# Rotary swap by transfers inside SBUF, early attention units among the last projections, and a negated row maximum

## The edit

The rotation matrix and its two matmuls per tile go. ScalarE writes the biased tile once; four transfers of 32 partitions swap the halves of each head inside SBUF, and the sign of the rotation is in the sine table. The rotary buffers are three deep instead of two. The score scale 1/8 is applied with the bias of q (and to bq), no longer in the exponential, and the row maximum is written negated by the reduction itself. The order of tiles and units changes: five tiles are projected first, then each of five more projections is followed by the turning of a unit, the scores of the next and the values of the one before. `att_out` moves to another place in SBUF, so weight piece 3 is loaded later; pieces 4 and 5 are split at the start of the expert stage.

```diff
-    c[i[first] + HD // 2, C_ROT + i[first]] = -1.0
-    c[i[~first] - HD // 2, C_ROT + i[~first]] = 1.0
...
+    c[:, C_SIN:C_SIN + N] = np.where(first, -1, 1)[:, None] * np.sin(angle)
...
-        self.ao = at("att_out", 24, [P, NT, HEADS * HD])
+        self.ao = at("att_out", 130, [P, NT, HEADS * HD])
...
-    units = [(t, h, n) for t in range(NT) for n in [4 if t < 2 else 2] for h in range(0, HEADS, n)]
+    units = [(0, 0, 4), (0, 4, 4), (1, 0, 4), (1, 4, 4), (0, 8, 4), (1, 8, 4), (2, 0, 2), (2, 2, 2), (0, 12, 4), (1, 12, 4)]
+    units += [(2, h, 2) for h in range(4, HEADS, 2)] + [(3, h, 2) for h in range(0, HEADS, 2)]
+    EARLY = 5
+    tiles = [("k", 0)] + [("q", c) for c in range(4)] + [("k", 1)] + [("q", c) for c in range(4, QT)]
+    proj_bank = [2, 3, 0, 1, 2] + [PROJ_BANK] * (len(tiles) - EARLY)
...
# sync
+            for j in range(len(tiles)):
+                sp.wait_ge(biased, j + 1)
+                if j >= 3:
+                    sp.wait_ge(summed, j - 2)
+                for a in range(4):
+                    b = a ^ 1
+                    sp.dma_start(m.qs[j % 3][a * 32:(a + 1) * 32, :], m.qb[j % 3][b * 32:(b + 1) * 32, :]).then_inc(swapped[j % 3], 16)
...
# gpsimd
-                pool.tensor_tensor(m.qbl[j % 2][:, :], m.qb[j % 2][:, :], m.qbh[j % 2][:, :].bitcast(F32),
-                                   ALU.subtract).then_inc(biased_lo, 1)
...
-            for n in (1, 2, 3, 0, 4, 5):
+            for n in (1, 2, 0, 3):
...
# tensor
-                pe.matmul(ps[:, ROT_BANK + j % 2, :], m.rot[:, :], m.qbh[j % 2][:, :], start=True, stop=False)
-                pe.matmul(ps[:, ROT_BANK + j % 2, :], m.rot[:, :], m.qbl[j % 2][:, :], start=False, stop=True).then_inc(rotated, 1)
...
+            for u in range(EARLY):
+                project_whole(EARLY + u)
+                if u == 0:
+                    project_v(2)
+                turn(u)
+                if u == 0:
+                    project_v(3)
+                score(u + 1)
+                if u:
+                    value(u - 1)
+            score(EARLY + 1)
+            for u in range(EARLY, AU):
...
# scalar
-                act.activation(m.qbh[j % 2][:, :], ps[:, PROJ_BANK + j % 2, :], ACT.Identity, bias=m.wT[:, col:col + 1]).then_inc(biased_hi, 1)
+                act.activation(m.qb[j % 3][:, :], ps[:, proj_bank[j], :], ACT.Identity, bias=m.wT[:, col:col + 1],
+                               scale=1.0 if kind == "k" else ATT_SCALE).then_inc(biased, 1)
...
+            for u in range(EARLY):
+                bias(EARLY + u)
+                split_hi(EARLY + u - 1)
+                move0(u)
+                exps(u + 1)
...
# vector
-                dve.tensor_tensor(m.qs[b][:, :], ps[:, ROT_BANK + b, :], m.const(C_SIN, N), ALU.mult).then_inc(sined, 1)
+                dve.wait_ge(swapped[b], 64 * (j // 3 + 1))
+                dve.tensor_tensor(m.qs[b][:, :], m.qs[b][:, :], m.const(C_SIN, N), ALU.mult).then_inc(sined, 1)
...
-                dve.tensor_reduce(m.amx[:, slot, 0:n].rearrange("p (b h) -> p b h", b=2), scores, AX, ALU.max).then_inc(maxed, 1)
-                dve.wait_ge(maxed, u + 1)
-                dve.tensor_scalar(m.anb[:, slot, 0:n], m.amx[:, slot, 0:n], -ATT_SCALE, None, ALU.mult).then_inc(bias_made, 1)
+                dve.tensor_reduce(m.anb[:, slot, 0:n].rearrange("p (b h) -> p b h", b=2), scores, AX, ALU.max,
+                                  negate=True).then_inc(bias_made, 1)
...
+            for u in range(EARLY):
+                split_lo(EARLY + u - 1)
+                if u == 0:
+                    values(2)
+                move1(u)
+                if u == 0:
+                    values(3)
+                maxes(u + 1)
+                invert(u)
+                if u:
+                    output(u - 1)
+                rotary(EARLY + u)
...
# expert stage, gpsimd
+            for n in (4, 5):
+                pieces.pool_hi(pool, n, m.const(C_ZERO).to_broadcast([P, D]))
+                pieces.lo(pool, n)
```

More of the change, by code:

```diff
@@ L46 @@
 C_HEAD = P + 2
-C_ROT, C_MASK, C_TRI, C_ONES, C_IOTA = (C_HEAD + k * P for k in range(5))
-C_COS = C_HEAD + 5 * P
+C_MASK, C_TRI, C_ONES, C_IOTA = (C_HEAD + k * P for k in range(4))
+C_COS = C_HEAD + 4 * P
 C_SIN = C_COS + N
@@ L71, in constants @@
     c[:, C_COS:C_COS + N] = np.cos(angle)
-    c[:, C_SIN:C_SIN + N] = np.sin(angle)
+    c[:, C_SIN:C_SIN + N] = np.where(first, -1, 1)[:, None] * np.sin(angle)
     c[:, C_PREF:C_PREF + E] = E - np.arange(E)[None, :]
@@ L115, in __init__ @@
         self.hc = small("hc_bar", [P, DC])
-        self.amx = small("att_max", [P, 4, 4])
         self.anb = small("att_bias", [P, 4, 4])
@@ L185, in __init__ @@
         self.q2 = at("q_hi_lo", 50, [P, HEADS, N], F32R)
[L186 to L191, removed]
+        self.qb = [at(f"q_biased{s}", 82 + 2 * s, [P, N]) for s in range(3)]
+        self.qc = [at(f"q_cos{s}", 88 + 2 * s, [P, N]) for s in range(3)]
+        self.qs = [at(f"q_swapped{s}", 146 + 2 * s, [P, N]) for s in range(3)]
         self.v = at("values", 186, [P, NT, (KV + 1) * HD])
@@ L1008, in self_attention @@
     ln = s.ln2 = Norm(m, sem, "ln2", True, True, [4, 5, 6, 7])
-    projected, biased, rotated, cosed, sined, summed, q_hi, k_hi, split_done = (sem(x) for x in (
-        "projected", "q_biased_made", "q_rotated", "q_cosed", "q_sined", "rotary_made", "q_hi_made", "k_hi_made",
-        "qk_lo_made"))
+    projected, biased, cosed, sined, summed, q_hi, k_hi, split_done = (sem(x) for x in (
+        "projected", "q_biased_made", "q_cosed", "q_sined", "rotary_made", "q_hi_made", "k_hi_made", "qk_lo_made"))
+    swapped = [sem(f"q_swapped{k}") for k in range(3)]
     v_ps, v_made, v_pad = sem("v_projected"), sem("v_made"), sem("v_padded")
-    scored, masked, maxed, bias_made, exped = (sem(x) for x in (
-        "att_scored", "att_masked", "att_maxed", "att_bias_made", "att_exp_made"))
+    scored, masked, bias_made, exped = (sem(x) for x in (
+        "att_scored", "att_masked", "att_bias_made", "att_exp_made"))
     turned, pt0, pt1, valued, inv, out_made = (sem(x) for x in (
@@ L1019, in self_attention @@
     ln.summed_from(xb, wo_done, x2)
-    rot_made, biased_hi, biased_lo = sem("rotation_made"), sem("q_biased_hi_made"), sem("q_biased_lo_made")
+    bq_scaled = sem("bq_scaled")
     wo_loaded, wo_hi, wo_lo = sem("wo_loaded"), sem("wo_hi_made"), sem("wo_lo_made")
-    PROJ_BANK, ROT_BANK, V_BANK = 2, 6, 4
+    PROJ_BANK, V_BANK = 7, 6
     ps = m.ps
     ident = m.const(C_IDENT, P)
-    units = [(t, h, n) for t in range(NT) for n in [4 if t < 2 else 2] for h in range(0, HEADS, n)]
+    units = [(0, 0, 4), (0, 4, 4), (1, 0, 4), (1, 4, 4), (0, 8, 4), (1, 8, 4), (2, 0, 2), (2, 2, 2), (0, 12, 4), (1, 12, 4)]
[3 more added lines that the diff above has]
+    proj_bank = [2, 3, 0, 1, 2] + [PROJ_BANK] * (len(tiles) - EARLY)
     AU = len(units)
@@ L1032, in outputs_through, with value_bank @@
     def outputs_through(t):
-        return sum(unit[0] <= t for unit in units)
+        return max(u for u, unit in enumerate(units) if unit[0] == t) + 1
+    def value_bank(u):
+        return 6 if u <= EARLY else 6 + u % 2
     def head_place(u, k):
@@ L1039, in head_place @@
         return k // (n // 2), k % (n // 2) * (t + 1) * P
-    tiles = [("k", c) for c in range(KV * HD // P)] + [("q", c) for c in range(QT)]
     pieces = s.pieces = Pieces(m, d, sem)
@@ L1050, in _ @@
             sp.dma_start(m.wo[:, :, :], d["Wo"].rearrange("(c p) n -> p c n", p=P)).then_inc(wo_loaded, 16)
+            for j in range(len(tiles)):
[5 more added lines that the diff above has]
+                    sp.dma_start(m.qs[j % 3][a * 32:(a + 1) * 32, :], m.qb[j % 3][b * 32:(b + 1) * 32, :]).then_inc(swapped[j % 3], 16)
             sp.wait_ge(projected, len(tiles))
-            sp.wait_ge(v_ps, NT)
-            for n in (1, 2, 3):
+            for n in (1, 2):
                 pieces.load(sp, n)
@@ L1060, in _ @@
                 pieces.load(sp, n)
+            sp.wait_ge(o_turned, NT)
+            pieces.load(sp, 3)
         @block.gpsimd
@@ L1065, in _ @@
             for j in range(len(tiles)):
-                pool.wait_ge(biased_hi, j + 1)
-                if j >= 2:
-                    pool.wait_ge(rotated, j - 1)
-                pool.tensor_tensor(m.qbl[j % 2][:, :], m.qb[j % 2][:, :], m.qbh[j % 2][:, :].bitcast(F32),
-                                   ALU.subtract).then_inc(biased_lo, 1)
-                if j >= 2:
-                    pool.wait_ge(split_done, j - 1)
-                pool.tensor_tensor(m.qc[j % 2][:, :], m.qb[j % 2][:, :], m.const(C_COS, N), ALU.mult).then_inc(cosed, 1)
+                pool.wait_ge(biased, j + 1)
+                if j >= 3:
+                    pool.wait_ge(split_done, j - 2)
+                pool.tensor_tensor(m.qc[j % 3][:, :], m.qb[j % 3][:, :], m.const(C_COS, N), ALU.mult).then_inc(cosed, 1)
                 if j < NT:
@@ L1089, in _ @@
         def _(pe):
[L1090 to L1095, removed]
```

(112 more changed lines are left out.)

## The computation

```python
def _rotary(t):
    ...
    x1, x2 = (t[..., :d // 2], t[..., d // 2:])
    t_rot = jnp.concatenate([-x2, x1], axis=-1)
    return t * cos + t_rot * sin
...
q = (x @ Wq + bq).reshape(b, s, NQ, D)
k = (x @ Wk + bk).reshape(b, s, NKV, D)
v = (x @ Wv + bv).reshape(b, s, NKV, D)
q = _rotary(q)
k = _rotary(k)
qg = q.reshape(b, s, NKV, g, D)
scale = 1.0 / jnp.sqrt(jnp.float32(D))
logits = jnp.einsum('bqhgd,bkhd->bhgqk', qg, k) * scale
logits = jnp.where(causal, logits, jnp.float32(-1e+30))
w = jax.nn.softmax(logits, axis=-1)
out = jnp.einsum('bhgqk,bkhd->bqhgd', w, v).reshape(b, s, NQ * D)
return out @ Wo + bo
```

## Where the time went without the edit

| What | Value |
|---|---|
| Median time, 3 runs | 858.81 us |
| Profiled execution: time, span | 858.24 us, 856.3 us |
| Granted TensorE clock, mean | 0.978 |
| TensorE (PE) busy | 796.4 us (93%) |
| VectorE (DVE) busy | 545.7 us (64%) |
| ScalarE (ACT) busy | 429.4 us (50%) |
| GpSimd (POOL) busy | 348.8 us (41%) |
| A 256 KB transfer of `x_res` to the output, issue to landing | 2.2 us |
| Load of a 1 MB weight piece, issue to landing | 4.9 us |

### One profiled run, no edit

One profiled execution on the slowest core, in us unless ns is written; L12 is line 12 of the kernel. 1 busy time (PEld: TensorE's weight loads), 2 busy tenths in 40 slices (PEclk: granted clock), 3 DMA queues, 4 the chain that ended last, 5 costly groups with the idle time before them and its releaser, 6 DMA issues. The chain is left out here.

```text
span 856.3 us, 10858 instructions
## 1 busy us (share of the span) xinstructions
PE 796.4 (93%) x3894; PEld 663.0 (77%) x3894; DVE 545.7 (64%) x784; ACT 429.4 (50%) x715; POOL 348.8 (41%) x257
## 2 busy tenths in 40 slices
PE   4999999999999999999787587999999989999997
PEld 3887888888888887778675587988788768888785
DVE  5324444644454448977489989836365268999792
ACT  5446554555555547654355454632223236778470
POOL 1565444564457437972165995070000211113000
PEclk9999999999999999999999699999999989999999
DMA  8332232332333115420203200020024337999571
GB/s 329 102 96 74 93 92 90 99 98 99 99 98 99 50 50 222 172 99 1 99 1 119 77 2 1 1 100 0 1 99 148 117 129 271 370 359 371 217 278 50
DMA packets 22789, 104.29 MB, mean 122 GB/s; under 512 B 3024, under 2 KB 4304, under 8 KB 15312
## 3 DMA queue, kind: packets, MB, share of 16 engines
q1 hardware_dynamic: 22736, 103.59, 34.0%
HBM read 102.53 MB, written 1.05 MB: 121 GB/s over the span
## 5 line engine op out<-in xcount | busy, mean ns | idle before, releaser
L752 DVE TENSOR_TENSOR partial_max<-partial_max,banks 128x512 f32<-128x512 f32 x60 | 41.2, 687 | 147.1 <-PE banks L458 147.1
L683 POOL TENSOR_TENSOR ctxT_lo<-ctxT,ctxT_hi 128x512 fp32r<-128x512 f32 x64 | 82.8, 1294 | 89.9 <-ACT ctxT_hi L565 89.8
L994 DVE TENSOR_TENSOR piece_lo<-piece,piece_hi 128x2048 fp32r<-128x2048 f32 x48 | 111.6, 2358 | 10.1 <-ACT piece_hi L984 9.9
L683 POOL TENSOR_TENSOR ctx_lo<-ctx,ctx_hi 128x512 fp32r<-128x512 f32 x64 | 84.5, 1320 | 74.6 <-ACT ctx_hi L569 74.4
L456 PE MATMUL banks<-g_hi,ctxT_hi 128*128 128x512 f32 x256 | 100.8, 394 | 3.8 <-DVE g_lo L835 2.8
L501 PE MATMUL banks<-probsT_hi,ctx_hi 128*128 128x512 f32 x256 | 100.8, 394 | 0.6 <-issue 0.4
L457 PE MATMUL banks<-g_hi,ctxT_lo 128*128 128x512 f32 x256 | 100.1, 391 | 0.0
L458 PE MATMUL banks<-g_lo,ctxT_hi 128*128 128x512 f32 x256 | 100.1, 391 | 0.0
L503 PE MATMUL banks<-probsT_lo,ctx_hi 128*128 128x512 f32 x256 | 99.8, 390 | 0.0
L502 PE MATMUL banks<-probsT_hi,ctx_lo 128*128 128x512 f32 x256 | 99.7, 389 | 0.0
L984 ACT ACTIVATE piece_hi<-piece 128x2048 fp32r<-128x2048 f32 x48 | 90.0, 1916 | 2.5 <-DMA piece<-in_pieces 2.5
(11 more groups left out here) (252 smaller groups left out, 1912.4 us busy)
## 6 DMA issues: line engine op xcount, KB each, us to landing
piece<-in_pieces SPq DMA_DIRECT2D x54, 1024.0 KB, 4.9
ctxT<-in_ctxT SPq DMA_DIRECT2D x32, 512.0 KB, 3.6
ctx<-in_ctx SPq DMA_DIRECT2D x32, 512.0 KB, 3.2
w_qv<-in_W_qv SPq DMA_DIRECT2D x4, 1024.0 KB, 5.6
w_q<-in_Wq SPq DMA_DIRECT2D x1, 2048.0 KB, 8.1
w_o<-in_Wo SPq DMA_DIRECT2D x1, 2048.0 KB, 8.5
x_res<-in_x SPq DMA_DIRECT2D x2, 512.0 KB, 4.4
out<-x_res SPq DMA_DIRECT2D x4, 256.0 KB, 2.2
```

The lines of the kernel that those rows point to most:

```text
L683: return pool.tensor_tensor(out, raw, hi.bitcast(F32), ALU.subtract)
L752: dve.tensor_tensor(part, part, ps[:, score_bank(n), :], ALU.max).then_inc(maxed, 1)
L994: eng.tensor_tensor(lo[:, :, :], raw[:, :, :], hi[:, :, :].bitcast(F32), ALU.subtract).then_inc(self.lo_made[n % self.SLOTS], 1)
```

## A guess before measuring

VectorE, working 55.5 of 60 us between 440 and 500 us, was taken to set the pace. Gaps 10, rotation 4, clock 3 to 4 and shorter chain 4 to 5 us, together 22, gave 837 us, between 824 and 850.

## On the chip

The edit saved 0.5% of the run time.

The changed kernel takes 854.21 us (853.54 to 854.81) against 858.67 us before, in the same session: a ratio of 0.995, 95% interval 0.9936 to 0.9965, so 4.5 us faster. Forecast were 837 us, between 824 and 850.

A forecast was written before the change was run, and what follows sets the result against it.

The forecast's parts named there:

- the filling of TensorE's gaps: Between 440 and 500 us, interleaved attention units fill about half of TensorE's 20.3 us of gaps, gaining 10 us.
- The rotation by transfers: Removing two rotation products per tile and their waits for GpSimd gives 9 us, partly counted already, so taken as 4 us.
- the clock: Between 440 and 500 us, TensorE's matmuls run at a lower granted clock after gaps; 3 to 4 us come back.
- The scaling of the maximum: Removing VectorE's scaling between maximum and exponential shortens later units' chain, gaining 4 to 5 of 10.8 us.
- The one way to a slower kernel: Unhidden transfers, ten tiles at 3 us each in line, cost 30 us against 22, giving 867 us; chance of slower 0.07.

## Afterwards

### Why the prediction was wrong

**The step that failed** is the filling of TensorE's gaps. The prediction counted 10 us gained for attention units put among the last projections, and that new order, with what moves with it (the place of `att_out`, the later load of piece 3), cost 4.4 us. The splitting of the experts' weight pieces by GpSimd, whose move the prediction put at nothing, cost 5.7 us. The rotation by transfers and the clock, counted as 7 to 8 us together, brought about 1.3 us. The scaling of the maximum, counted as 4 to 5 us, brought 13.5 us.

**The main cause of the measured gain is the negated maximum.** The reduction writes the row maximum negated, so the small VectorE operation that scaled it goes. Made alone in the kernel before (with the score scale moved to the bias of q), this took the time from 858.8 to 845.3 us, 13.5 us. With the operation put back behind the maximum in the changed kernel, and the score scale left with the bias, the time went from 854.2 to 871.1 us. The change as a whole brings 4.5 us because the rest of it costs about 9 us.

**Why an operation on two or four numbers per partition costs that much.** It reads and writes SBUF on VectorE, and in these traces it doesn't get through while GpSimd runs its long operation on SBUF. The row of all its instances in the kernel before (ns: least, median, most):

```profile
L1349 DVE TENSOR_SCALAR att_bias<-att_max x24: 168/272/3522, 471.1 to 559.5; 128x2 f32<-128x2 f32 x16, 128x4 f32<-128x4 f32 x8
```

Together they are 17.8 us; 24 at the least duration would be 4.1. Three instances in order of time (start us, us), and GpSimd's operations that ran then:

```profile
496.48 3.00 DVE L1349 TENSOR_SCALAR att_bias<-att_max 128x4 f32<-128x4 f32 x1
513.89 2.80 DVE L1349 TENSOR_SCALAR att_bias<-att_max 128x2 f32<-128x2 f32 x1
521.76 3.52 DVE L1349 TENSOR_SCALAR att_bias<-att_max 128x2 f32<-128x2 f32 x1
```

```profile
494.91 4.54 POOL L994 TENSOR_TENSOR piece_lo<-piece,piece_hi 128x2048 fp32r<-128x2048 f32 x1
512.13 4.53 POOL L994 TENSOR_TENSOR piece_lo<-piece,piece_hi 128x2048 fp32r<-128x2048 f32 x1
520.73 4.53 POOL L994 TENSOR_TENSOR piece_lo<-piece,piece_hi 128x2048 fp32r<-128x2048 f32 x1
```

Each ends where GpSimd's ends: 499.48 and 499.45, 516.69 and 516.66, 525.28 and 525.26. Undisturbed, the operation took 0.17 us, as the eleven instances from 527 us on did, when GpSimd stood idle. The exponentials wait for it, the turning for them, and VectorE's next copies stand behind it. At the first of the three, TensorE's next work was held up by 2.97 us:

```profile
500.21 1.06 PE L1160 MATMUL banks<-consts,att_probs 128*128 128x128 f32 x8 [2.97 <-ACT att_probs L1261]
```

That the operation stands on the chain of each unit is not enough to make it dear. Two maxima of the last query tile in the kernel before, with GpSimd idle, and two where the maximum is negated alone:

```profile
551.06 1.22 DVE L1347 TENSOR_REDUCE att_max<-banks 128x2 f32<-128x1024 f32 x1
554.64 1.22 DVE L1347 TENSOR_REDUCE att_max<-banks 128x2 f32<-128x1024 f32 x1
```

```profile
534.49 1.23 DVE L1351 TENSOR_REDUCE att_bias<-banks 128x2 f32<-128x1024 f32 x1
538.07 1.22 DVE L1351 TENSOR_REDUCE att_bias<-banks 128x2 f32<-128x1024 f32 x1
```

The units follow 3.58 us apart with the scaling and without it: at 0.17 us it is hidden there. No run moved GpSimd's work away while the scaling stayed; that the collision is the price rests on these traces.

The Trainium skill, page "SBUF — State Buffer", section "Who interferes with whom", says that VectorE's tensor_scalar can take a port pair that it shares with GpSimd, that the later of the two then waits for the whole instruction of the other, and that a tensor_reduce on trn2 never does. The traces agree: the scaling took up to 3.52 us, and the reduction before the first instance above kept its 1.22 us inside the same GpSimd operation:

```profile
495.22 1.22 DVE L1347 TENSOR_REDUCE att_max<-banks 128x4 f32<-128x1024 f32 x1
```

It reads PSUM, though, so the trace doesn't tell whether the kind of instruction or the place of its input spares it. The prediction didn't draw on this.

**Scaling counted as 4 to 5 us: the term that was mis-sized.** The prediction saw 10.8 us of busy time for the last sixteen units, rightly put it on the chain of every unit, and then took less than half. Alone it measured 13.5 us. A mean of 675 ns for the sixteen operations on two numbers per partition, where the least of the row above is 168 ns, was the sign that the busy time was a wait; it hid in VectorE's busy share, which the prediction read as an engine that sets the pace by its work.

**New order counted as 10 us gained: wrong in sign.** The prediction let the interleaved units fill half of TensorE's gaps between 440 and 500 us. With transfers and negation in the old order the kernel took 844.05 us; in the new order, with the splitting of pieces 4 and 5 left in its old place, 848.48 us: the order, with what moves with it, costs 4.4 us. The gaps changed place. In the interleaved part scores run one unit ahead instead of two, so scores, maximum, exponentials and turning of one unit stand in line, and TensorE's waits are spread over the stretch; the longest, which end at 444.5, 468.8 and 495.0 us, are 7.65, 3.65 and 4.44 us. After them its work runs at a lower granted clock: 0.77 from 440 to 460 us with 13.5 us of work in it, where the old order with the same parts has 1.00 there, with 17.8 us of work, and its low stretch, 0.59, from 460 to 480 us, where TensorE works only 4.8 us. The loss lies in the attention stage, and not behind it, where piece 3 is split: in the profiled executions of these two kernels it is 286.3 us from the last value product to the end in the new order and 286.7 in the old (555.1 to 841.8). How the 4.4 us divide between waits, clock and the rest that moves with the order was not measured. That VectorE makes the low halves of q and k ahead of the next maximum doesn't explain it: with these low halves made later, the changed kernel took 855.9 us instead of 854.2.

**Rotation counted as 4 us, the clock as 3 to 4: too much.** The transfers alone in the kernel before measured 1.1 us, and about 1.3 us beside the negation (845.3 to 844.05). From the fourth tile on they were hidden, as forecast (64 KB landed in 2.0 us); at the first three tiles VectorE waited 7.9 us for them, and what that cost was not measured apart. The matmuls that went took less of TensorE's time than their busy time of 4.7 and 4.2 us, since they overlap: they start 0.23 us apart where both products run undisturbed, so some 4.6 us for all twenty. And TensorE waited at the first scores instead. The clock gave nothing back: its mean in the profiled executions is 0.978 before and after.

**Not counted at all: the weight pieces.** The prediction said nothing on pieces 3 to 5, whose splitting moved behind the attention stage. There a normalization took 4.01 us instead of 0.55, until GpSimd's operation on piece 3 ended, and a comparison 2.47 instead of 0.19, until that on piece 5 ended. With pieces 4 and 5 split early again and piece 3 after them, the kernel took 848.48 us, 5.7 us less, and both operations were short. By these ends it is the same collision that the negation removed, moved to another place.

**The sum.** 13.5 + 1.3 - 4.4 - 5.7 = 4.7 us, and 4.5 us were measured. The direction was right, with only a fifth of the forecast gain, and by luck: the scaling, worth three times what was counted, outweighed a loss of 9 us in the rest, where 17 to 18 us of gain were forecast. The one way to a slower kernel that the prediction named, transfers that aren't hidden at all ten tiles, didn't happen.

### What to carry to other kernels

When a small VectorE operation on SBUF has a mean far above its least duration, set its ends beside those of GpSimd's operations: it may be waiting, and its price is then up to the length of the other's instruction, not its own size. Fold such operations into ones that aren't held up, and before GpSimd work is moved, look at which VectorE operations on the path it will run beside. A gap in TensorE's time is not a place to put work as long as the order around it still ends in the same chain; and a change of several parts is best measured part by part, since here the best version, 844.05 us, is the transfers and the negation without the new order.

### What the runs showed of the hardware that was not expected

A VectorE operation on 128x4 numbers took 4.31 us beside a GpSimd operation of 4.52 us, ending at its end, though it takes 0.17 us with GpSimd idle; the profile books the whole as busy time of VectorE. The same page and section of the Trainium skill also states that a VectorE operation with two inputs in SBUF contends with a GpSimd operation that reads SBUF; the comparison of 128x32 numbers, with two such inputs, agrees with 2.47 us instead of 0.19.

Not every VectorE operation on SBUF is held up. In the changed kernel a reciprocal from SBUF to SBUF took its usual 0.15 us in the midst of a GpSimd operation of 4.56 us:

```profile
523.88 0.15 DVE L1382 RECIPROCAL att_inv<-att_sum 128x2 f32<-128x2 f32 x1
```

```profile
521.87 4.56 POOL L988 TENSOR_TENSOR piece_lo<-piece,piece_hi 128x2048 fp32r<-128x2048 f32 x1
```
